# Moving every second weight load from the GpSimd queue to the SyncE queue

### Which function is being tuned?

```python
def attn(x):                              # x: [8, 2048, 1024], already normalized
    x = ln(x, ln1_w, ln1_b)
    qk = silu(x @ Wqk.T + bqk)            # 256 wide
    v = silu(x @ Wv.T + bv)               # 2048 wide
    quad_q, lin_q, quad_k, lin_k = map(rope, heads(qk * gamma + beta))
    att = relu(quad_q @ quad_k.T / 64 + bias) ** 2       # in groups of 64 tokens
    lin_kv = lin_k.T @ v / n
    gate = silu(x @ Wg.T + bg)
    out = gate * (att @ v + lin_q @ lin_kv)
    return ln(out @ Wo.T + bo, ln2_w, ln2_b)

def fake_quant_weight(w):
    scale = max(abs(w)) / 127
    return clip(round(w / scale), -128, 127) * scale

def linear(x, W, b, A, B):
    return x @ fake_quant_weight(W).T + b + 2 * (x @ A.T) @ B.T

def ffn(x):                               # W_fc: [4096, 1024], W_proj: [1024, 4096]
    return linear(gelu(linear(x, W_fc, ...)), W_proj, ...)

x = x + layernorm(attn(layernorm(x)))
x = x + layernorm(ffn(layernorm(x)))
```

### Which lines change?

Four places that picked SyncE or GpSimd by the parity of the tile now always take SyncE. The waits that each load has for its buffer, and the buffers, are the same. The stores of the rounded tiles stay with GpSimd.

```diff
@@ quant_max
-            ldt = dma("sync" if b == 0 else "gpsimd", stg, w2[:, c, j, :],
+            ldt = dma("sync", stg, w2[:, c, j, :],
                       deps=last(xtp[b]) + (list(start_deps) if i == 0 else []),
-                      ctr_name="qld" if b == 0 else "qlg")
+                      ctr_name="qld")
@@ jit_quant
-        ldt = dma("sync" if b == 0 else "gpsimd", stg, w_src,
-                  deps=last(xtp[b]), ctr_name="qld" if b == 0 else "qlg")
+        ldt = dma("sync", stg, w_src, deps=last(xtp[b]), ctr_name="qld")
@@ first FFN product, second half of the tokens
-                wdep = dma("sync" if wb == 0 else "gpsimd",
+                wdep = dma("sync",
                            AW[:, wb * 1024:(wb + 1) * 1024], scjA[o1],
...
-                           ctr_name="wfl" if wb == 0 else "wfg")
+                           ctr_name="wfl")
@@ second FFN product, passes that do not round
-                    wdep = dma("sync" if wb == 0 else "gpsimd",
+                    wdep = dma("sync",
                                WSLB[:, wb * 1024:(wb + 1) * 1024],
                                spj3[:, fc, :],
...
-                               ctr_name="wpl" if wb == 0 else "wpg")
+                               ctr_name="wpl")
```

### What does the profiler show before the change?

One profiled execution on the slowest core, in us unless ns is written; L12 is line 12 of the kernel. 1 busy time (PEld: TensorE's weight loads), 2 busy tenths in 40 slices (PEclk: granted clock), 3 DMA queues, 4 the chain that ended last, 5 costly groups with the idle time before them and its releaser, 6 DMA issues.

```text
span 2625.9 us, 17264 instructions; the slowest of 8 cores (2585.4 to 2625.9 us)
## 1 busy us (share of the span) xinstructions
PE 1279.2 (49%) x5596; PEld 540.9 (21%) x5596; DVE 771.1 (29%) x1246; ACT 326.1 (12%) x437; POOL 228.4 (9%) x368
## 2 busy tenths in 40 slices
PE   1111239950562662652660466673333634897554
PEld 0000126620220221220220122221111211332221
DVE  3333320043213113114105555545555024000102
ACT  0021102210111112102102111110001000220000
POOL 1000000001110110110110011101100000000000
PEclk9999769975786786886885678786665975999887
DMA  1111542125353442543443233322322330222333
GB/s 17 36 53 56 155 118 33 25 89 159 33 65 59 47 67 51 48 71 49 45 75 49 64 96 96 96 80 100 107 97 88 96 100 25 60 60 63 97 96 96
DMA packets 159952, 191.89 MB, mean 73 GB/s; under 512 B 83717, under 2 KB 108294, under 8 KB 159799
## 3 DMA queue, kind: packets, MB, share of 16 engines
q0 software_dynamic: 113632, 110.46, 22.4%
q1 hardware_dynamic: 46232, 80.34, 9.6%
HBM read 204.70 MB, written 29.36 MB: 89 GB/s over the span
## 4 chain that ended last, share of the span: by engine, by line
DMA 31%; PE 26%; DVE 24%; issue 12%; ACT 6%; DVEq 1%; POOL 1%; POOLq 0%; ACTq 0%; SPq 0%
PE PC L235 8%; PE PBIG L235 7%; DMA XT<-wpjT 6%; DMA XT<-wfcT 5%; DMA WSLB<-scr_pj 5%; DMA AW<-wgT 5%; DMA WSLB<-woT 5%; PE PA L235 4%; DVE FSCR L524 3%; PE PD L235 3%; DVE FSC L528 3%; ACT AZQ L244 2%; DVE ST L366 2%; DVE ST L364 2%; DVE ISCR L521 2%
## 5 line engine op out<-in xcount | busy, mean ns | idle before, releaser
L235 PE MATMUL PBIG<-WSLB,AV 128*128 128x512 bf16 x512 | 156.5, 435 | 285.6 <-DVE WSLB L531 149.1
L235 PE MATMUL PBIG<-AY,AW 128*128 128x512 bf16 x704 | 184.2, 421 | 70.7 <-DVE AW L531 60.5
L364 DVE BATCH_NORM_STATS2 ST<-PBIG 128x6 f32<-128x512 f32 x16 | 11.1, 695 | 654.0 <-PE PBIG L232 654.0
L235 PE MATMUL PBIG<-IDENT,AZQ 128*128 128x128 bf16 x192 | 30.6, 297 | 304.1 <-DVE AZQ L910 132.4
L235 PE MATMUL PC<-AY,AW 128*128 128x512 bf16 x252 | 98.1, 555 | 131.8 <-DMA AW<-wgT 104.0
L744 DVE TENSOR_TENSOR AGT<-PA,GATEE 128x512 bf16<-128x512 f32 x64 | 44.3, 691 | 292.0 <-ACT GATEE L244 155.1
L235 PEld LDWEIGHTS PBIG<-WSLB,AV 128*128 128x128 bf16 x512 | 47.8, 104 | 385.0 <-issue 353.7
L235 PE MATMUL PBIG<-WSLB,AGT 128*128 128x512 bf16 x256 | 74.0, 416 | 95.6 <-DMA WSLB<-woT 91.0
L485 DVE TENSOR_REDUCE MXP<-XT 128x1 f32<-128x1024 f32 x64 | 77.9, 1219 | 131.0 <-DMA XT<-wfcT 72.4
L235 PE MATMUL PC<-AW,AY 128*128 128x256 bf16 x512 | 68.7, 278 | 85.2 <-DMA AW<-wvT 85.2
L521 DVE TENSOR_SCALAR ISCR<-XT,QS 128x1024 int32<-128x1024 f32 x64 | 48.0, 750 | 208.3 <-DMA XT<-wpjT 109.0
(11 more groups left out here) (234 smaller groups left out, 1970.0 us busy)
## 6 DMA issues: line engine op xcount, KB each, us to landing
XT<-wfcT POOLq DMA_DIRECT2D x32, 512.0 KB, 4.7
XT<-wfcT SPq DMA_DIRECT2D x32, 512.0 KB, 4.0
XT<-wpjT SPq DMA_DIRECT2D x32, 512.0 KB, 4.3
XT<-wpjT POOLq DMA_DIRECT2D x32, 512.0 KB, 4.6
AW<-wgT POOLq DMA_DIRECT2D x64, 256.0 KB, 4.6
WSLB<-woT POOLq DMA_DIRECT2D x64, 256.0 KB, 4.4
WSLB<-scr_pj POOLq DMA_DIRECT2D x48, 256.0 KB, 2.8
WSLB<-scr_pj SPq DMA_DIRECT2D x48, 256.0 KB, 2.8
```

The source lines that it names most:

```text
L235: e.matmul(o, a, b, start=s1, stop=s2))
L364: s1 = vop(lambda e: e.bn_stats(out=ST6[:, 0:6], in_=src[:, 0:512]), deps=deps)
```

### How fast was the old version?

| quantity | value |
|---|---|
| time, median of 2 runs | 2618.11 us (2610.26 to 2625.97) |
| the profiled execution: its time, its span | 2627.42 us, 2625.9 us |
| spans of the 8 cores in it | 2585.4 to 2625.9 us |
| busy: TensorE, VectorE, ScalarE, GpSimd | 49%, 29%, 12%, 9% of the span |
| chain that ended last, by engine | DMA 31%, TensorE 26%, VectorE 24%, issue 12%, ScalarE 6% |
| granted TensorE clock, mean of the span | 0.797 |
| 1482 to 1738 us (first FFN product, rounding) | TensorE busy 166.42 us, VectorE 141.56 us, clock 0.80, 96 GB/s |
| 1738 to 2003 us (second FFN product, rounding) | TensorE busy 113.57 us, VectorE 141.40 us, clock 0.70, 96 GB/s |
| issue to landing, float32 FFN weights (512 KB) | 4.0 and 4.3 us from SyncE, 4.7 and 4.6 us from GpSimd |
| issue to landing, bf16 W_proj tiles (256 KB) | 2.8 us from either |
| issue to landing, V weights (512 KB, GpSimd) | 7.3 us |

### What happened to the run time?

The edit saved 12.5% of the run time.

| | before | after |
|---|---|---|
| time, median | 2630.54 us (10 runs, 2610.26 to 2652.53) | 2294.75 us (11 runs, 2285.64 to 2314.77) |
| ratio after / before | | 0.8746, 95% interval 0.8714 to 0.8778 |
| profiled execution, span | 2625.9 us | 2308.0 us |
| granted TensorE clock, mean | 0.797 | 0.832 |

What follows compares the result with a forecast made beforehand. The prediction took the kernel, where the change acts, to be bound by VectorE together with waits for loads, not by TensorE. It summed 2618 - 198 - 75 = 2345 us, range 2305 to 2420.

Steps and rivals of the forecast that it cites:

- The main cause: FFN weight rounding stages: odd loads freed from behind GpSimd's stores cut a tile pair from 15.95 to 9.72 us, saving 198 us.
- VectorE bound and a rising clock: Rounding stages: a pair takes 2 x 4.86 = 9.72 us, VectorE bound; TensorE's 5 us per tile shortens as its clock rises.
- The earlier V product: V loads no longer behind sixteen paced loads in GpSimd's queue: V starts at about 295 instead of 370.39, 75 us earlier.
- the loads of finished bf16 tiles: Later loads of finished bf16 weights: same round trip on either queue (2.8 us), so counted as zero.
- The risk that was named: One queue at about 160 GB/s stretches landing to 13.4 us; second weight's maximum pass grows 146 us, giving about 2689 us.

### Why was the prediction right in two causes and too small in its sum?

**The main cause, as forecast: 199 us from the order of GpSimd's queue.** In the stages that round the FFN weights, tiles alternate between the two halves of a staging buffer, `XT`. The float32 load of every odd tile stood on GpSimd right behind the store of the tile before, and that store waits for the tile's last rounding step. In the kernel before (timeline, start and duration first):

```profile
1541.42 1.28 DVE L524 SCALAR_TENSOR_TENSOR FSCR<-XT,QS,ISCR 128x1024 f32<-128x1024 f32 x1
...
1550.96 0.54 POOL L222 DMA_DIRECT2D scr_fc<-AW  x1 [4.31 <-DVE AW L531]
```

The first line is the last step of an odd tile that reads its half of `XT`; the load of the next odd tile could have gone out when it ended, near 1542.7 us, but it went out at 1551.63, behind the store of the second line. So the load started only when VectorE needed it, and VectorE idled 6.1 to 6.2 us in each pair of tiles. The forecast took 32 x 6.2 = 198 us from this. With the odd loads left on GpSimd and merely listed ahead of the stores the kernel took 2431.17 us instead of 2630.34, 199 us less, and the stretch from the first to the last rounding step went from 517.9 to 319.4 us, as in the changed kernel (319.1 us). What the move to SyncE does here is to take the load out from behind the store; the other queue's speed adds nothing measurable.

**VectorE bound and a rising clock: right.** The forecast set a pair at 2 x 4.86 = 9.72 us and expected TensorE to fit, because its clock would rise. The pair measures 9.72 us; the granted clock in the first rounding stage went from 0.80 to 0.99, and TensorE waits 0.7 us for each rounded tile. Before, TensorE had idled about 6 us in each pair, and the first of the pair's two groups of 16 matmuls ran slower than the second:

```profile
1561.79 6.19 PE L235 MATMUL PBIG<-AY,AW 128*128 128x512 bf16 x16 [5.72 <-DVE AW L531]
...
1568.44 3.63 PE L235 MATMUL PBIG<-AY,AW 128*128 128x512 bf16 x16
```

The granted clock was 0.50 (the 1.2 GHz level) in the first 3 us of the first group and 1.00 (2.4 GHz) in the whole second group. In the changed kernel the groups behind gaps of 0.7 us run at 1.00 and take 3.61 us each.

**The earlier V product, as forecast: 75 us predicted, 77 us measured.** The first two V loads stood in GpSimd's queue behind the sixteen odd loads of the pass that looks for the first FFN weight's largest magnitude, and VectorE frees the buffers of these one at a time, some 6 us apart. With only the loads of the two maximum passes on SyncE the V loads go out when the query-key product ends, the V product starts at 296 instead of 370 us, and the kernel took 2553.10 us, 77 us less. One size was off without harm: from the issue of the first V loads to the start of V the changed kernel took 12.3 us where 9 to 10 had been counted. The median landing of the V loads was 9.3 to 9.6 us in the three profiles in which they move beside the maximum-pass loads, against 5.8 to 7.3 us in the others; that these loads are the reason was not tested by itself.

**The step that failed: the loads of finished bf16 tiles were sized at zero.** These are the rounded tiles that later passes load back, even ones by SyncE and odd ones by GpSimd before the change. The forecast read "the same round trip on either queue (2.8 us)" from the medians of issue to landing. With the bf16 loads alone on SyncE the kernel took 2585.13 us, 45 us less; with all of them on GpSimd in the changed kernel, 2346.57 us, 52 us more than 2294.75. The 2.8 us are the W_proj tiles' alone: for the W_fc tiles the same view of the kernel before has 2.8 us from GpSimd and 2.5 from SyncE. They are also the landing of each queue beside the other one: alone, SyncE landed these tiles in 2.6 us and GpSimd in 2.9. And a landing time covers only a part of the way. What counts in a double-buffered stream that waits for its loads is the way from the end of the matmuls that free the buffer to the landed tile: 3.42 us by GpSimd and 2.63 us by SyncE. Of these 0.79 us, 0.46 us lie before the issue, where no landing time shows them, and 0.33 us in the landing. With alternating queues the slower way set the round for both buffers: a pass of the second product took 99 to 106 us in the three profiles with alternating loads, 100 to 102 us with all on GpSimd and 89 to 91 us with all on SyncE. The chain of waits of the kernel before had 0.48 us of this in it, in the piece called issue between GpSimd's wait and the load. Adding the measured 45 us to the forecast's sum of 273 gives 318 us, which would have put 2618 - 318 = 2300 us as the prediction. The sum also started from the median of two runs, 2618 us; ten runs gave 2630.54. From there 318 us lead to 2313 us, and the 18 us left to 2294.75 have not been placed; beside intervals of 10 to 13 us to either side on each of the three parts they are not told apart from zero.

The Trainium skill points the same way: its page "DMA: Bandwidth & Descriptors", section "Specifications", gives about 1 us to the first byte for a load issued by GpSimd and about 0.6 us for one by SyncE. These runs agree in sign and show 0.79 us for the whole way; with the page's 0.4 us the three passes of the second product would have been forecast 3 x 16 x 0.4 = 19 us shorter, an estimate from that page.

**The risk that was named did not come.** The strongest way to end not faster was that one queue, at about 160 GB/s from every core, stretches landing to 13.4 us and costs 146 us in the second maximum pass (16 x 9 is 144). The two rounding stages moved 148 and 161 GB/s, nearly all of it SyncE's loads and GpSimd's stores, and the float32 tiles landed in a median of 4.6 and 4.2 us.

### What carries over to other kernels?

Before the speed of a queue, look at what stands ahead of a load in it: a prefetch listed behind a store that waits for the current tile is no prefetch, and listing it ahead gave 199 us here without touching a queue. For a stream that waits on its loads, size the whole way from the instruction that frees the buffer to the landed tile, from the chain of waits; the medians of issue to landing leave out the time before the issue. When two buffers of one stream use ways of different length, the longer one can set the pace of both, as it did here: alternating queues were no faster than GpSimd's alone.

### What did the runs show of the hardware beyond expectation?

In the chains of waits a load by GpSimd spends 0.48 us between its last satisfied wait and its issue, one by SyncE 0.03 us. A load by GpSimd also takes longer to land when GpSimd's queue is the only one loading: a median of 2.9 us for a 256 KB bf16 tile, against 2.6 us by SyncE alone. And one queue was enough: in the rounding stages SyncE's carried both float32 weights at 148 and 161 GB/s with median landings of 4.6 and 4.2 us. Two queues at 96 GB/s had 4.0 and 3.9 us on SyncE and 4.8 and 4.7 us on GpSimd.
